# Selective scan: y written in row order by ScalarE, the four directions added by one folded product

## The diff under test

The drain of a block goes to a new tile `plain`, and four further ScalarE copies at four successive tiles write its four directions into `y` in row order. Since all directions then agree in position, one product with `fold` (four stacked 32x32 identities) adds them; `skip` products stay. The two half-projections `raw` go to tiles 4 and 6 of a unit in place of both at 6; `xs` to 8 and 10 in place of 8 and 9; the merge of image 0 to tiles 14 and 15; its tokens to tiles 11 and 13 of unit 4; the last image's `skip` to 5 and 7 and its folds to 11 and 12. The GpSimd and ScalarE steps that split the second image's rows move later. The last block is copied out in halves by both engines, two directions each, and each half is folded as it is ready.

```diff
-RAW_AT, XS_AT = 6, (8, 9)
-MERGE_AT, TOKENS_AT = (10, 14), (4, 5)
-LAST_MERGE_AT = (8, 9)
+RAW_AT, RAW_READ_AT, XS_AT = (4, 6), 8, (8, 10)
+MERGE_AT, TOKENS_AT = (14, 15), (11, 13)
+SKIP_AT, LAST_MERGE_AT = (5, 7), (11, 12)
+ORDER_AT, LAST_ORDER_AT = 9, 7
+MID_AT, LOW_AT = NS + 7, NS + 9
...
+def ordered_at(t):
+
+    u, n = t // NS, t % NS
+    order = n - (LAST_ORDER_AT if u == UNITS - 1 else ORDER_AT)
+    return [(u - 1, order)] if u and 0 <= order < DIRS else []
...
-        def merge(out, m, o, h, blocks):
+        def merge(out, h, blocks):
 
             for b in blocks:
-                rows = quadrant(b + h)
-                if o == 0 and (m < B - 1 or b < DB - 1):
-                    nc.tensor.matmul(out[rows, :], skip[:, b * 32:(b + 1) * 32], xT[:, m, half(h)], start=True, stop=False)
-                last = nc.tensor.matmul(out[rows, :], k.ident[:, quadrant(o)], scan_half(y[:, b, :], o, h), start=False, stop=(o == DIRS - 1))
+                last = nc.tensor.matmul(out[quadrant(b + h), :], sc.fold[:, :], y[:, b, half(h)], start=False, stop=True)
             return last
+
+        def skipped(out, m, h):
+
+            for b in range(DB):
+                nc.tensor.matmul(out[quadrant(b + h), :], skip[:, b * 32:(b + 1) * 32], xT[:, m, half(h)], start=True, stop=False)
...
             if u and n == DRAIN_AT:
                 act.wait_ge(summed, NS * u)
-                out(ysum[:, :], y[:, (u - 1) % DB, :], ACT.Copy).then_inc(y_ready, 1)
+                out(ysum[:, :], sc.plain[:, :], ACT.Copy).then_inc(drained, 1)
+            for v, o in ordered_at(t):
+                act.wait_ge(drained, v + 1)
+                nc.scalar.activation(y[quadrant(o), v % DB, :].rearrange("p (r w) -> p r w", w=W), scan_view(sc.plain[quadrant(o), :], o),
+                                     ACT.Copy).then_inc(y_ready, 1)
...
         def sums():
             act.wait_ge(summed, TILES96)
-            out(ysum[:, half(0)], y[:, DB - 1, half(0)], ACT.Copy).then_inc(y_ready, 1)
+            for h in range(2):
+                for o in (2, 3):
+                    nc.scalar.activation(y[quadrant(o), DB - 1, half(h)].rearrange("p (r w) -> p r w", w=W), scan_half(ysum[quadrant(o)], o, h),
+                                         ACT.Copy).then_inc(y_ready, 1)
...
         def y_out():
             dve.wait_ge(summed, TILES96)
-            nc.vector.tensor_copy(y[:, DB - 1, half(1)], ysum[:, half(1)]).then_inc(y_last_ready, 1)
+            for h in range(2):
+                for o in (0, 1):
+                    nc.vector.tensor_copy(y[quadrant(o), DB - 1, half(h)].rearrange("p (r w) -> p r w", w=W),
+                                          scan_half(ysum[quadrant(o)], o, h)).then_inc(y_last_ready, 1)
```

## What the kernel has to compute

```python
B_SZ, H_DIM, W_DIM, D_MODEL = (2, 32, 32, 96)
N_STATE = 16
K_DIRS = 4
...
def _cross_merge(ys, h, w):
    b, _, d, l = ys.shape
    ys = ys[:, 0:2] + jnp.flip(ys[:, 2:4], axis=-1)
    y1 = jnp.transpose(ys[:, 1].reshape(b, d, w, h), (0, 1, 3, 2)).reshape(b, d, l)
    return ys[:, 0] + y1
...
def step(h_prev, t):
    x_t, dt_t, B_t, C_t = t
    dA = jnp.exp(dt_t[..., None] * A)
    dBx = (dt_t * x_t)[..., None] * B_t[:, :, None, :]
    h = dA * h_prev + dBx
    y = jnp.einsum('bkdn,bkn->bkd', h, C_t)
    return (h, y)
...
ys = _selective_scan(xs, dts, A, Bs, Cs)
ys = ys + Ds.reshape(1, K_DIRS, d, 1) * xs
y = _cross_merge(ys, h, w)
```

## Baseline

| what | value |
|---|---|
| time, median of 3 runs | 777.18 us (772.16 to 791.05) |
| profiled execution, time | 772.76 us |
| its span on the slowest core (core 0) | 770.8 us |
| spans of the 8 cores | 751.7 to 770.8 us |
| PE, DVE, ACT, POOL busy on core 0 | 623.4, 518.4, 289.7, 359.9 us |
| first multiply of the scan to end of its last scan | about 288 to 618 us |
| product at L1255 (merge), 96 records | 30.9 us busy |

### Its profile

One profiled execution on the slowest core, in us unless ns is written; L12 is line 12 of the kernel. 1 busy time (PEld: TensorE's weight loads), 2 busy tenths in 40 slices (PEclk: granted clock), 3 DMA queues, 4 the chain that ended last, 5 costly groups with the idle time before them and its releaser, 6 DMA issues.

```text
span 770.8 us, 10637 instructions; the slowest of 8 cores (751.7 to 770.8 us)
## 1 busy us (share of the span) xinstructions
PE 623.4 (81%) x4204; PEld 330.2 (43%) x4204; DVE 518.4 (67%) x765; ACT 289.7 (38%) x404; POOL 359.9 (47%) x193
## 2 busy tenths in 40 slices
PE   1876639998827686987979878999879988998885
PEld 0555526663817522322322332223323336666564
DVE  3339924522276339998899999888999745576522
ACT  0229301332155263535536444335434212244431
POOL 4014122211000036899799896979899521121001
PEclk9985557996768699989999989999989999569969
DMA  7811070000103038921406980012111000000000
GB/s 165 212 39 18 17 217 4 1 1 0 54 0 71 14 101 213 235 56 56 116 27 169 204 200 28 28 28 55 28 54 28 0 0 2 1 1 12 12 1 20
DMA packets 28562, 47.94 MB, mean 62 GB/s; under 512 B 18089, under 2 KB 19330, under 8 KB 27586
## 3 DMA queue, kind: packets, MB, share of 16 engines
q1 hardware_dynamic: 28514, 47.27, 24.1%
HBM read 42.24 MB, written 5.01 MB: 61 GB/s over the span
## 4 chain that ended last, share of the span: by engine, by line
PE 31%; DVE 19%; issue 10%; ACT 3%; POOL 1%; DVEq 0%; ACTq 0%
PE s_banks L1273 10%; DVE s_banks L1458 7%; DVE s_state L1469 7%; PE s_banks L1255 4%; PE s_banks L1237 4%; PE s_banks L1761 2%; PE s_banks L1232 2%; PE s_banks L1788 2%; PE s_banks L197 1%; PE s_banks L1782 1%; PE s_banks L1732 1%; PE s_banks L1722 1%; PE s_banks L1714 1%; DVE w_bias L1614 1%; DVE s_c_rep L153 1%
## 5 line engine op out<-in xcount | busy, mean ns | idle before, releaser
L1534 POOL TENSOR_TENSOR s_state<-s_state,s_c_rep 128x1024 f32<-128x1024 f32 x95 | 222.5, 2362 | 44.4 <-DVE s_state L1469 44.2
L1273 PE MATMUL s_banks<-s_state,ident 128*128 128x512 f32 x384 | 191.9, 634 | 3.3 <-ACT scan_y L1364 3.3
L1469 DVE TENSOR_TENSOR_SCAN s_state<-s_decay,s_banks 128x1024 f32<-128x1024 f32 x75 | 171.5, 2287 | 2.8 <-ACT s_decay L1364 0.3
L1273 PEld LDWEIGHTS s_banks<-s_state,ident 128*128 128x128 f32 x384 | 74.6, 201 | 121.0 <-issue 102.5
L1458 DVE TENSOR_TENSOR s_banks<-s_dx,s_banks 128x1024 f32<-128x1024 f32 x75 | 90.9, 1212 | 26.0 <-PE s_banks L1232 21.0
L1364 ACT ACTIVATE s_decay<-s_dt,s_a_neg 128x1024 f32<-128x1024 f32 x75 | 84.9, 1143 | 45.3 <-DVE s_state L1469 45.2
L1232 PE MATMUL s_banks<-s_rows,s_sel 96*128 96x512 bf16 x138 | 45.0, 410 | 30.7 <-DVE s_state L1469 30.7
L1364 ACT ACTIVATE s_banks<-s_dt,s_a_neg 128x1024 f32<-128x1024 f32 x21 | 23.5, 1118 | 100.2 <-DVE s_state L1469 100.2
L1522 POOL TENSOR_TENSOR s_b_rep<-s_dx,s_b_rep 128x1024 f32<-128x1024 f32 x21 | 49.5, 2359 | 0.0
L1469 DVE TENSOR_TENSOR_SCAN s_state<-s_banks,s_b_rep 128x1024 f32<-128x1024 f32 x21 | 47.6, 2266 | 0.9 <-PE s_banks L1273 0.9
L145 POOL TENSOR_TENSOR w_w_n_rstd<-w_w_n_var,minus_half 128x4 f32<-128x4 f32 x12 | 12.2, 1014 | 76.1 <-DVE w_w_n_var L140 76.1
(11 more groups left out here) (224 smaller groups left out, 964.7 us busy)
## 6 DMA issues: line engine op xcount, KB each, us to landing
s_c_rep<-scratch_rows SPq DMA_DIRECT2D x120, 128.0 KB, 4.4
s_b_rep<-scratch_rows SPq DMA_DIRECT2D x84, 128.0 KB, 2.8
tw_chunk<-in_tw SPq DMA_DIRECT2D x5, 1152.0 KB, 20.5
tw_chunk<-in_tw SPq DMA_DIRECT2D x2, 1536.0 KB, 27.3
scratch_parts<-s_part SPq DMA_DIRECT2D x2, 768.0 KB, 4.2
scratch_rows<-s_rest SPq DMA_DIRECT2D x2, 512.0 KB, 3.5
x<-in_x SPq DMA_DIRECT2D x2, 384.0 KB, 3.8
scratch_mix<-b_acc SPq DMA_DIRECT2D x3, 256.0 KB, 2.7
```

What stands on the lines that cost most here:

```text
L1273: last = nc.tensor.matmul(ysum[:, half(h)], k.ident[:, :], state[:, t % RING, half(h)], start=(n == 0), stop=(n == NS - 1))
L1469: nc.vector.tensor_tensor_scan(state[:, t % RING, :], factor, term, 0.0, ALU.mult, ALU.add).then_inc(scanned, 1)
L1534: nc.gpsimd.tensor_tensor(state[:, t % RING, :], state[:, t % RING, :], c_rep[:, n, :], ALU.mult).then_inc(weighted, 1)
```

## Forecast, written ahead of the run

VectorE was taken to pace the scan, waiting only for late B rows from TensorE. Terms of 12, 4, 1 to 2 and about 1 us were summed to 18 us, less 2 us for moved waits: 761 us, range 747 to 771 us.

## On the chip

The kernel now needs 3.6% less time.

The changed kernel takes 745.70 us (median of 5 runs, 741.22 to 751.65) against 772.16 us for the kernel before on the same chip (median of 5 runs). The ratio is 0.9639, with a 95% interval of 0.9602 to 0.9676: faster by 3.6%. The ratio is taken from fast executions alone, those in which no die is held back at a lower clock, so it is not the quotient of the two medians. The forecast of 761 us was 2.1% under the 777.18 us known then; the kernel before came out 5.0 us lower beside the changed one.

What follows compares the result with a forecast made beforehand.

Steps and rivals of the forecast that it cites:

- late B rows set the pace: Scan: VectorE's multiply and scan follow without a gap except where TensorE delivers a B row late.
- The merge's term: Merges of images 0 and 1: VectorE's 6.5 and 5.4 us of waiting come nearly all back, 12 us.
- The term for the projections' places: Units 1 and 2: parting the two raw projections by two tiles returns about half of 7.1 us of waits, 4 us.
- The 2 us held back for waits that only move: Whole forecast: 2 us of the 18 us gain are left to waits that only move.
- The end behind the last tile: Behind the last tile: shorter merging less smaller copies gains 1 to 2 us, TensorE's backlog about 1 us more.
- its backlog: TensorE's backlog at the last tile: gives about 1 us more.
- ScalarE's copies hide: Scan tiles: four added copies per block, 1.02 us each, beside a 1.1 us exp, should hide within VectorE's 3.1 us.
- The way to a slower time: ScalarE in the scan: strided or backward copies of about 4 us each bring 40 us of new waits, about 800 us.

## Afterwards

### Why the prediction was right in its direction and too small

The main cause of the measured 3.6% is that VectorE no longer waits for B rows that TensorE delivers late: between the first and the last scan the median core needs 315.6 us in place of 337.1 us, 21.5 us of the 26.9 us by which the median spans differ. Half of it comes from the fold, the one product that adds the four directions (11.1 us with it alone), half from the new places of other work among the scan's tiles (10.5 us with them alone). The forecast was a gain of 16 us (761 us) and the kernel ran 745.7 us, just under the lower bound of 747 us. Of the 15.3 us between the two, 5.0 us are the base: the forecast counted from 777.18 us, and the kernel before took 772.16 us beside the changed one. The other 10.3 us are gain, 26.5 us in place of 16 us; from 777.18 us the same gain would have ended at 750.7 us, inside the range.

- **That late B rows set the pace where the change acts was right.** VectorE's multiply and scan run without a gap in nearly all of the changed scan: on core 0, 2.4 us of waits for TensorE remain in units 1 to 5 (a unit is a block of 16 tiles) where there were 21.9 us.
- **The merge's term, 12 us, was right.** It rested on eight groups of TensorE records becoming two short ones. With the fold alone, all work but the merge at its old places, VectorE's waits in units 3 to 5 fell by 11.1 us (13.0 to 1.9 us, medians) and the scan by 11.1 us, and the kernel ran at 0.9825 of the time before. The forecast's “about 11 us of TensorE become 2 us” is added up wrongly: four groups of 1.06 us and four of 2.23 us make 13.2 us, and 11 us is what goes. Its total does not use that figure.
- **The term for the projections' places was the step that failed: 4 us predicted, 10.5 us measured for all the new places.** The forecast put all the waits of units 1 and 2 down to the projections, expected half of them back from parting the two raw ones, and gave no price to moving the second image's row split, ScalarE's and GpSimd's work on its rows. With only the new places, and the merge as it was, the scan shortened from 337.1 to 326.6 us, and the kernel ran at 0.9843. Three things were missed. First, the largest wait, in unit 1, came mostly from the row split: ScalarE stood 4.78 us in its queue before a step of it that waited for GpSimd; ScalarE's copy of the finished sum out of its banks stood behind that step, and so TensorE waited 3.3 us to start the next block's sum. Moving that step alone behind the copy took unit 1 from 7.5 to 1.1 us; parting the projections alone left 5.8 us there. Second, parting the projections (the tokens moved with them) returned all of unit 2's waits (3.3 us) and another 1.9 us in unit 4, which the forecast did not count at all. With the 1.7 us in unit 1, it returned 5.0 us in units 1 and 2, near the 4 us forecast; what the row split's step returned, 6.4 us in unit 1 when it was moved alone, was in no term. Third, the forecast read one core: on core 0 unit 2 waited 1.0 us, while four other cores waited 4.0 us at the same place. TensorE's granted clock around that wait was 0.96 on core 0 and 0.75 on those four.
- **The 2 us held back for waits that only move were about right.** On core 0, 2.2 of the 2.4 us that remain stand at tiles without a wait before: 0.6 us at tile 10 of unit 3 and 1.6 us at tile 8 of unit 5. The one in unit 5 goes with TensorE's clock: from the scan of tile 4 to that of tile 8 the granted clock was 0.70 to 0.76 on cores 0 to 4, which waited 1.2 to 1.6 us there, and 0.95 or 0.96 on cores 5 to 7, which did not.
- **The end behind the last tile, 2 to 3 us predicted, came out at first and was partly lost again.** On core 0 TensorE's sums end 4.1 us behind the last scan in place of 5.4 us, a gain of 1.3 us where about 1 us was forecast for its backlog. The token products behind the merge start 9.6 us behind the last scan in place of 13.8 us, so the merge gave 2.9 us more, where 1 to 2 us were forecast. But their sixteen records took 3.70 us in place of 2.00 us, as TensorE's clock had fallen, which the forecast put at nothing. The window layer's first product starts 14.0 us behind the last scan in place of 16.5 us. From the last scan to the end of the span the cores of one execution differ by more than the change; the recurring values, 144.8 us before and 143.2 to 143.6 us after, leave some 1.2 us.
- **That ScalarE's copies hide was right, though not at the price given.** Each was priced at 1.02 us; the two column orders take 2.04 us. The way to a slower time needed about 4 us per copy, and VectorE waited for ScalarE's decay only once in the whole scan, 0.27 us at its first tile, as before.

Some 4 us of the gain between the median spans stay unexplained by the scan and the end. Of them 1.6 us lie ahead of the first scan, where the change adds one small reduction and moves nothing, and where the cores of one execution differ by 8 us or more (272.9 to 283.0 us before, 272.8 to 281.2 us after). About 2 us are the rest of the 3.4 us between the medians behind the last scan.

### What to carry to other kernels

When a wait is put down to the engine that delivered late, ask what that engine had itself been waiting for: here it was two queues further on, a GpSimd step that held ScalarE's in-order queue with the drain of a PSUM sum behind it. Where four orders of the same data must be added, write each once in the common order on an engine with slack and add them in one product; TensorE, for which the pace-setting VectorE waited, then reads without stride and once. Read the waits on all cores before pricing one, and TensorE's granted clock beside them, since the same stall took 1.0 us on one core at a granted clock of 0.96 and 4.0 us on others at 0.75.

### What the runs showed of the hardware

A column order costs twice a row order, on two engines. TensorE's group of six records took 2.23 us with the transposed views and 1.06 us with the others, reversed rows included, and 1.06 us throughout when all four read along the rows; ScalarE's copy of 32x1024 took 2.04 us against 1.04 us. The Trainium skill's page "SBUF — State Buffer", in "Door 1: The DMA port swizzle (why [64,N] ≈ [32,N])", states that reads which leave a 16-byte line each time are penalised; the trace agrees, since the column orders step by 32 floats and take twice as long. Out of PSUM the same step cost ScalarE nothing in copies of 32x512: its four copies of the last block, two of a reversed row order and two of a column order, all take 0.59 us (core 7, shortest, median and longest in ns):

```profile
L1444 ACT ACTIVATE scan_y<-s_banks x4: 587/588/589, 597.3 to 599.2; 32x512 f32<-32x512 f32 x4
```

TensorE's clock fell behind the last scan. In the first 25 us there the mean granted clock was 1.00 on six cores and 0.86 on two before, and 0.80 on four and 0.93 on four after. The new end brings this: with the fold alone, which has the same end, no core kept 1.00 either (0.80 on five, 0.93 on three), while of the 40 cores of the kernel before and the four runs with the old end 35 did. These are stretches of core 0, after (us of the stretch, then busy time of PE, PEld, DVE, ACT and POOL, the granted clock, DMA):

```profile
597.00:601.00 4.00, 4.00 (x11) 1.68 (x9) 2.77 (x11) 0.00 (x0) 0.98 (x1) 1.00 0.00 0
601.00:605.00 4.00, 2.01 (x4) 0.28 (x4) 3.41 (x7) 2.94 (x5) 0.04 (x1) 0.95 0.00 0
605.00:609.00 4.00, 3.22 (x12) 2.11 (x11) 1.65 (x11) 0.65 (x2) 2.01 (x3) 0.50 0.00 0
609.00:613.00 4.00, 3.22 (x16) 2.98 (x16) 2.25 (x13) 1.43 (x4) 1.57 (x2) 0.50 0.01 2
```

While ScalarE and VectorE make the eight copies TensorE is busy for 2.01 of 4 us, and then the granted clock is 0.50, its lower level of 1.2 GHz, for the next 8 us; before, with the longer merge in the same place, it stayed at 1.00 on this core. The sixteen records of the token products took 3.70 us at the lower level and 2.00 us before, as these rows of core 0 before show, a product's and a stretch's:

```profile
632.09 2.00 PE L1261 MATMUL s_banks<-ident,s_rest 128*128 128x96 f32 x16 [1.26 <-ACT s_rest L1364]
...
630.00:634.00 4.00, 2.74 (x18) 1.86 (x16) 2.25 (x13) 1.57 (x3) 1.09 (x2) 1.00 0.01 2
```

The Trainium skill's page "TensorE: Matmul & The Clock Gate", in "What's actually happening", states that the array is throttled unless recent activity releases it; the trace agrees. So of the 4.2 us that the shorter end had gained on core 0 when the token products began, they gave back 1.7 us; what the lower clock cost behind them, no run separated.

The clock fell within the scan too. Before, TensorE stood idle for 3.32 us in unit 1, waiting for the copy of the finished sum; in the next 3 us the granted clock went down to 0.50, and eight records of the sum's products took 5.40 us, against 3.60 us at 1.00 where that wait had been removed.
